# An attention and FFN kernel: the first norm's statistics finished for two tiles at a time on GpSimd, and the query's features laid out by halves of the heads

## The chip, the cores and the metric

The kernel runs on one core of a Trainium2 chip. The time is the device time of one execution in microseconds (us), and the time of a kernel is the median of its runs. Engines: PE is TensorE (PEld its weight loads), DVE is VectorE, ACT is ScalarE, POOL is GpSimd, SP is SyncE, which here does nothing but issue DMAs. Lnnn is a line of the kernel before.

## The reference

```python
x = x + xattn(layernorm(x), ctx, ctx, Wq, bq, Wk, bk, Wv, bv, Wo, bo)   # x (8, 1024, 512), ctx (8, 64, 512)
x = x + ffn(layernorm(x), w_freq_real, w_freq_imag, bias)

def xattn(query, key, value, ...):        # 16 heads of 32
    q = query @ Wq.T + bq;  k = key @ Wk.T + bk;  v = value @ Wv.T + bv
    scores = einsum('bqhd,bkhd->bhqk', q, k) / sqrt(32)
    out = einsum('bhqk,bkhd->bqhd', softmax(scores), v)
    return out @ Wo.T + bo

def ffn(x, w_real, w_imag, bias):
    return real(ifft(einsum('bnd,do->bno', fft(x), w_real + 1j * w_imag))) + bias
```

The norm subtracts the row's mean and divides by sqrt(variance + 1e-5). The FFN is linear, so the kernel works out one real 512 by 512 matrix for it at the start.

## The kernel before

**Set-up.** Up to about 85 us the keys, the values and the FFN's matrix are made. After that 64 tiles of 128 rows go through a software pipeline; a batch is 8 tiles (TPB = 8).

**Splitting.** Each operand of a product is kept as two fp16 parts, HIGH and LOW, and a product is three passes over them. So every product needs on its left side: the whole tile in fp32, its high half (ACT, `high`), the rest (`rest`: whole minus high, on POOL for n1, q and n2, on DVE for the attention's output and the probabilities), and one DMA transpose of both parts.

**A tile's way.** SP loads x (two tiles per DMA, into a ring of 12 slots of two tiles) -> DVE `stat1` (bn_stats) and `moments1` (bn_aggr) -> POOL `deviation1`, which makes `vareps`, `rstd` (a tensor_tensor with pow and the constant column `minus_half`) and `minus_mean` -> ACT `first_norm` and `n1_high` -> POOL `n1_rest` -> SP `turn_n1` -> PE `queries` -> DVE `take_q` -> ACT `q_high` -> POOL `q_rest` -> SP `turn_q` -> PE `scores` -> DVE `maximum`, `shift` -> ACT `exponentials`, `p_high` -> DVE `p_rest` -> SP `turn_p` -> PE `values` -> DVE `reciprocals`, `take_o` -> ACT `o_high` -> DVE `o_rest` -> SP `turn_o` -> PE `project` -> DVE `residual` (adds to the row to which POOL's `add_bo` has added a bias) -> DVE `stat2`, `moments2` -> POOL `deviation2` -> ACT `second_norm`, `n2_high` -> POOL `n2_rest` -> SP `turn_n2` -> PE `forward` -> DVE `result` (after POOL's `add_bias`) -> SP stores two tiles.

**What sets the order.** Each engine runs its instructions in program order. `staged` writes a step k out by hand as a list of (lag, stage): the stage is done for tile k - lag. A negative lag is work ahead of time. The lists:

```python
SP:   (-8, load), (8, store), (4, turn_o), (-4, turn_n1), (-1, turn_q), (6, turn_n2), (1, turn_p)
POOL: (7, n2_rest), (-4, n1_rest), (6, deviation2), (-2, add_bo), (-1, q_rest), (7, add_bias), (-6, deviation1)
DVE:  (-6, stat1), (8, result), (1, maximum), (1, shift), (3, reciprocals), (-2, take_q), (3, take_o), (4, o_rest),
      (5, residual), (-6, moments1), (1, p_rest), (5, stat2), (5, moments2)
ACT:  (-5, first_norm), (-1, place_keys), (1, exponentials), (1, p_high), (-5, n1_high), (6, second_norm), (6, n2_high), ...
PE:   (1, scores), (-2, queries), (3, values), (5, project), (7, forward)
```

`load` acts on even tiles and `store` on odd ones. Batches 1 to 6 run in a hardware loop whose body is 8 steps; there the values awaited are held in registers (`due(..., alone=True)`). The first steps and the last batch are written out.

**Names and lines.** L383 is the helper `rest` on POOL; L402, L405 and L415 are vareps, the pow and minus_mean of both norms; L430 `add_bias`, L442 `add_bo`; L817 `stat1`, L821 `moments1`, L789 `result`, L805 `maximum`, L672 the helper `rest` on DVE (`o_rest`), L839 `p_rest`; L333 load, L320 store, L348 `turn_o`; L1076 `forward`. `q_parts` is [P, 2, g, u, part, 32]: for each of 8 pairs g the heads g and g + 8 (u = 0 and 1) with both parts, which the transpose reads as one row of 1024.

Of the kernel before, what the change touches and what calls it, by code (L numbers as in the profile page):

```python
# [27 lines left out]
P = 128  # L28
# [20 lines left out]
def xattn_ffn_kernel(nc, x, ctx, Wq, bq, Wk, bk, Wv, bv, Wo, bo, w_real, w_imag, bias, cos_sin, identity, out):  # L49
# [21 lines left out]
    with stack:  # L71
# [22 lines left out]
        powers = sb("powers", [P, 8], F32)  # L94
        gains = sb("gains", [P, 3, 8], F32)
        factors = sb("factors", [P, 4], F32)
        minus_half = sb("minus_half", [P, 1], F32)
        wide = sb("wide", [P, C, D], F32)

        most = sb("most", [P, 2, HEADS], F32)  # L100
        per_sum = sb("per_sum", [P, 2, HEADS], F32)
        stats = sb("stats", [P, 2, 2, 6], F32)
        moments = sb("moments", [P, 2, 4, 2], F32)
        vareps = sb("vareps", [P, 2, 4], F32)
        rstd = sb("rstd", [P, 2, 4], F32)
        minus_mean = sb("minus_mean", [P, 2, 4], F32)


        early = ExitStack()
# [261 lines left out]
        @block.gpsimd  # L371
        def _(pool):
            pool.memset(minus_half[:], -0.5).then_inc(filled, 1)
            pool.memset(value_blocks[:].rearrange("p a b g w -> p (a b g w)").bitcast(F32), 0.0).then_inc(filled, 1)
            pool.memset(key_stack[:, 1].rearrange("p g n -> p (g n)").bitcast(F32), 0.0).then_inc(filled, 1)
            pool.wait_ge(filled, 3)
            for head in range(2):
                rows_of = slice(head * KEYS, head * KEYS + KEYS)
                pool.memset(value_blocks[rows_of, HIGH, :, :, 2 * HD + head:2 * HD + head + 1], 1.0).then_inc(ones_set, 1)
            pool.wait_ge(ones_set, 2)  # L380

            def rest(to, whole, high):
# [15 lines left out]
            def deviation(b, t, moments_made, sum_made, done, norm):  # L398

                slot = slice(t % 4, t % 4 + 1)  # L400
                due(pool, (moments_made, at(b, t) + 1), alone=True)
                pool.tensor_scalar(vareps[:, norm, slot], moments[:, norm, t % 4, 1:2], EPS, 2.0 ** (-2 * LN_GAIN),  # L402
                                   ALU.add, ALU.mult).then_inc(sum_made, 1)
                due(pool, (sum_made, at(b, t) + 1), alone=True)
                pool.tensor_tensor(rstd[:, norm, slot], vareps[:, norm, slot], minus_half[:], ALU.pow).then_inc(done, 1)  # L405
# [5 lines left out]
            def shift_of(b, t, deviation_made, done, norm):  # L411

                slot = slice(t % 4, t % 4 + 1)
                due(pool, (deviation_made, at(b, t) + 1), alone=True)
                pool.tensor_scalar(minus_mean[:, norm, slot], moments[:, norm, t % 4, 0:1], rstd[:, norm, slot], -1.0,  # L415
                                   ALU.mult, ALU.mult).then_inc(done, 1)

            def deviation1(b, t):
                deviation(b, t, x_moments, x_var_eps, x_rstd, 0)
                shift_of(b, t, x_rstd, x_shift, 0)  # L420

            def deviation2(b, t):
                deviation(b, t, x2_moments, x2_var_eps, x2_rstd, 1)
                shift_of(b, t, x2_rstd, x2_shift, 1)

            def add_bias(b, t):

                due(pool, (n2_made, at(b, t) + 1), alone=True)
                row = row_tile(b, t)
                pool.tensor_tensor(row, row, bias_rows[:], ALU.add).then_inc(x2b_made, 1)  # L430

            def n1_rest(b, t):
                due(pool, (n1_hi, at(b, t) + 1), alone=True)
                rest(n1_parts[:, t % 2, LOW], n1[:, t % 2], n1_parts[:, t % 2, HIGH]).then_inc(n1_lo, 1)

            def add_bo(b, t):

                if t == 0 and isinstance(b, int):
                    pool.wait_ge(rows_in, 32)
                due(pool, (n1_made, at(b, t) + 1), alone=True)  # L440
                row = row_tile(b, t)
                pool.tensor_tensor(row, row, bo_rows[:], ALU.add).then_inc(xb_made, 1)  # L442

            def q_rest(b, t):
                due(pool, (q_hi, at(b, t) + 1), alone=True)
                parts_of = q_parts[:, t % 2].rearrange("p g u a d -> p a u g d")
                rest(parts_of[:, LOW], q_sum[:, t % 2].rearrange("p (u g d) -> p u g d", u=2, d=HD),
                     parts_of[:, HIGH]).then_inc(q_lo, 1)
# [12 lines left out]
            step(0, -6)  # L461
            spectrum_rest(7)
            for k in range(-5, 0):
                step(0, k)
            for k in range(4):
                step(0, k)
            steps(pool, step, 4)

        @block.scalar
        def _(act):  # L470
# [73 lines left out]
            def first_norm(b, t):  # L544
                if t == 0 and isinstance(b, int):
                    act.wait_ge(g_made, 2 * C)
                due(act, (x_shift, at(b, t) + 1))
                due(act, (n1_lo, at(b, t) - 1))
                act.activation(n1[:, t % 2], row_tile(b, t), ACT.Identity, bias=minus_mean[:, 0, t % 4:t % 4 + 1],  # L549
                               scale=rstd[:, 0, t % 4:t % 4 + 1]).then_inc(n1_made, 1)  # L550

            def second_norm(b, t):
                due(act, (x2_shift, at(b, t) + 1))
                due(act, (n2_lo, at(b, t) - 1))
                act.activation(n2[:, t % 2], row_tile(b, t), ACT.Identity, bias=minus_mean[:, 1, t % 4:t % 4 + 1],
                               scale=rstd[:, 1, t % 4:t % 4 + 1]).then_inc(n2_made, 1)
# [105 lines left out]
        def _(dve):  # L662
# [469 lines left out]
```

## Time and profile before

| | |
|---|---|
| median of 3 runs | 755.85 us (755.44 to 758.63) |
| profiled execution | 755.07 us, its span 753.3 us |
| PE busy | 674.3 us, 90% |
| DVE busy | 617.7 us, 82% |
| POOL busy | 608.0 us, 81% |
| ACT busy | 431.2 us, 57% |
| packets of the DMA queue, share of 16 engines | 97.7% |
| mean granted clock of TensorE | 0.986 |

Busy time is summed by the profiler's spans, which can overlap a little; packets of the DMA engines overlap too, so their share can pass 100% in a stretch. A timeline's row gives start, duration, engine, line, operation, tile, and in brackets how long the engine sat idle before and what ended that.

### The profile page before, as it was taken

How to read it: one execution, taken by the hardware profiler on the slowest of the kernel's cores; microseconds unless marked ns; L12 is line 12 of the kernel's file. 1: busy time of each engine (PE TensorE's matmuls, PEld its weight loads, DVE VectorE, ACT ScalarE, POOL GpSimd, SP SyncE). 2: the span in 40 equal slices, each digit the busy share in tenths (PEclk: the TensorE clock that was granted, in tenths of full speed). 3: DMA queues.
4: the chain of work that ended last, by engine and by line, in shares of the span. 5: the costliest groups of instructions: out<-in, count | busy, mean ns of one | idle time of the engine just before them, and what ended most of it. 6: DMA issues, size and time to landing. Idle time of an engine off the chain costs nothing.

```text
span 753.3 us, 18810 instructions
## 1 busy us (share of the span) xinstructions
PE 674.3 (90%) x6332; PEld 361.0 (48%) x6332; DVE 617.7 (82%) x930; ACT 431.2 (57%) x581; POOL 608.0 (81%) x729
## 2 busy tenths in 40 slices
PE   5899766898989999999999999999999999999886
PEld 4788533444445444444444444444444444455432
DVE  2688659999998988888888888888888988889952
ACT  3453565656666665656566656565666666555521
POOL 3145788799998999999999999899989999995553
PEclk9999998999999999999999999999999999999998
DMA  9463599999999999999999999999999999999982
GB/s 274 176 167 114 105 173 174 194 185 215 217 202 219 211 211 213 210 214 216 215 209 214 207 205 213 209 211 218 213 212 208 203 210 217 185 199 190 176 168 84
DMA packets 427908, 147.91 MB, mean 196 GB/s; under 512 B 413792, under 2 KB 415456, under 8 KB 427744
## 3 DMA queue, kind: packets, MB, share of 16 engines
q1 hardware_dynamic: 427872, 147.44, 97.7%
q8 instruction: 21, 0.34, 0.2%
q14 instruction: 15, 0.12, 0.0%
HBM read 26.28 MB, written 16.78 MB: 57 GB/s over the span
## 4 chain that ended last, share of the span: by engine, by line
POOL 32%; PE 26%; issue 15%; DVE 11%; DMA 10%; ACT 3%; SPq 2%; POOLq 1%; DVEq 0%; ACTq 0%
POOL q_parts L383 8%; POOL n_parts L383 7%; PE ps_ffn L1076 7%; PE ps_proj L1065 7%; DMA n2T<-n_parts 7%; POOL rows L430 6%; PE ps_q L1040 6%; POOL rstd L405 4%; POOL vareps L402 2%; DVE most L805 2%; DMA oT<-o_parts 2%; PE ps_o L1053 2%; POOL rows L442 2%; PE ps_s L1027 1%; DVE shifted L811 1%
## 5 line engine op out<-in xcount | busy, mean ns | idle before, releaser
L1076 PE MATMUL ps_ffn<-ffn,n2T 128*128 128x512 f16 x768 | 178.4, 382 | 34.1 <-DMA n2T<-n_parts 33.2
L1040 PE MATMUL ps_q<-WqT,n1T 128*128 128x512 f16 x768 | 181.6, 387 | 2.4 <-DVE q_sum L799 2.4
L1065 PE MATMUL ps_proj<-WoT,oT 128*128 128x512 f16 x768 | 176.3, 379 | 8.2 <-DMA oT<-o_parts 8.2
L383 POOL TENSOR_TENSOR n_parts<-n,n_parts 128x512 f16<-128x512 f32 x128 | 149.7, 1187 | 16.9 <-ACT n_parts L474 15.8
L1076 PEld LDWEIGHTS ps_ffn<-ffn,n2T 128*128 128x128 f16 x768 | 71.1, 98 | 139.7 <-DMA n2T<-n_parts 48.0
L549 ACT ACTIVATE n<-rows,minus_mean,rstd 128x512 f32 (+1 forms) x64 | 52.0, 813 | 148.7 <-POOL minus_mean L415 148.6
L575 ACT ACTIVATE prob<-shifted,factors 128x1024 f32<-128x1024 f32 x64 | 73.4, 1148 | 85.9 <-DVE shifted L811 85.9
L383 POOL TENSOR_TENSOR q_parts<-q_sum,q_parts 128x512 f16<-128x512 f32 x64 | 119.0, 1860 | 0.0
L1040 PEld LDWEIGHTS ps_q<-WqT,n1T 128*128 128x128 f16 x768 | 71.1, 99 | 85.5 <-issue 9.6
L1065 PEld LDWEIGHTS ps_proj<-WoT,oT 128*128 128x128 f16 x768 | 70.6, 98 | 85.3 <-DMA oT<-o_parts 6.3
L839 DVE SCALAR_TENSOR_TENSOR prob_parts<-prob,prob_parts 128x1024 f16<-128x1024 f32 x64 | 89.3, 1395 | 3.0 <-ACT prob_parts L581 2.9
L405 POOL TENSOR_TENSOR rstd<-vareps,minus_half 128x1 f32<-128x1 f32 x128 | 72.4, 566 | 18.3 <-POOL vareps L402 3.1
L430 POOL TENSOR_TENSOR rows<-rows,bias_rows 128x512 f32 (+1 forms) x64 | 85.8, 1341 | 0.0
L789 DVE SCALAR_TENSOR_TENSOR rows<-ps_ffn,factors,rows 128x512 f32 (+1 forms) x64 | 47.8, 747 | 46.2 <-POOL rows L430 32.2
L474 ACT ACTIVATE n_parts<-n 128x512 f16<-128x512 f32 x128 | 79.6, 622 | 6.8 <-DMA n1T<-n_parts 4.1
L442 POOL TENSOR_TENSOR rows<-rows,bo_rows 128x512 f32 (+1 forms) x64 | 81.0, 1266 | 0.1
L811 DVE TENSOR_TENSOR shifted<-ps_s,most 128x1024 f32<-128x1024 f32 x64 | 78.4, 1225 | 2.7
L805 DVE TENSOR_REDUCE most<-ps_s 128x16 f32<-128x1024 f32 x64 | 77.7, 1214 | 2.6 <-PE ps_s L1027 2.6
L851 DVE SCALAR_TENSOR_TENSOR rows<-ps_proj,factors,rows 128x512 f32 (+1 forms) x64 | 48.0, 750 | 26.6 <-PE ps_proj L1065 26.3
L581 ACT ACTIVATE prob_parts<-prob 128x1024 f16<-128x1024 f32 x64 | 67.6, 1057 | 3.0
L415 POOL TENSOR_SCALAR minus_mean<-moments,rstd 128x1 f32<-128x1 f32 x128 | 47.3, 370 | 19.6 <-POOL rstd L405 16.4
L1053 PEld LDWEIGHTS ps_o<-value_blocks,probT 128*128 128x128 f16 x1536 | 55.0, 97 | 14.6 <-DMA probT<-prob_parts 0.3
(132 smaller groups left out, 841.3 us busy)
## 6 DMA issues: line engine op xcount, KB each, us to landing
rows<-in_x_dram SPq DMA_DIRECT2D x32, 512.0 KB, 4.3
out_dram<-rows SPq DMA_DIRECT2D x32, 512.0 KB, 3.6
key_stack<-ffn SPq DMA_DIRECT2D x12, 128.0 KB, 2.7
raw<-in_ctx_dram SPq DMA_DIRECT2D x1, 1024.0 KB, 6.2
raw<-in_L_xattn_Wk_dram SPq DMA_DIRECT2D x4, 256.0 KB, 7.6
raw<-in_L_xattn_Wv_dram SPq DMA_DIRECT2D x1, 1024.0 KB, 10.4
wide<-cos_sin_dram SPq DMA_DIRECT2D x1, 1024.0 KB, 12.6
raw<-n_L_ffn_w_freq_real_dram SPq DMA_DIRECT2D x2, 512.0 KB, 9.4
```

The lines of the kernel that those rows point to most:

```text
L383: return pool.tensor_tensor(to, whole, high, ALU.subtract)
L405: pool.tensor_tensor(rstd[:, norm, slot], vareps[:, norm, slot], minus_half[:], ALU.pow).then_inc(done, 1)
L430: pool.tensor_tensor(row, row, bias_rows[:], ALU.add).then_inc(x2b_made, 1)
L442: pool.tensor_tensor(row, row, bo_rows[:], ALU.add).then_inc(xb_made, 1)
L474: return act.activation(to, whole, ACT.Copy)
L575: act.activation(prob[:], shifted[:].rearrange("p h n -> p (h n)"), ACT.Exp, scale=factors[:, SCORES:SCORES + 1]).then_inc(p_made, 1)
L805: dve.tensor_reduce(most[:, t % 2], scores, AX.X, ALU.max).then_inc(s_max, 1)
L811: dve.tensor_tensor(shifted[:], scores, most[:, t % 2].unsqueeze(2).to_broadcast([P, HEADS, KEYS]), ALU.subtract).then_inc(s_shifted, 1)
L839: dve.scalar_tensor_tensor(out=prob_parts[:, t % 2, LOW], in0=prob[:], scalar=2.0 ** P_GAIN, in1=prob_parts[:, t % 2, HIGH], op0=ALU.mult, ...
L1040: last = pe.matmul(ps_q[:], n1T[:, t % 2, left, c], WqT[:, right, :, c, :], start=(c == 0 and i == 0), stop=(c == C - 1 and i == 2))
L1065: last = pe.matmul(ps_proj[:], oT[:, t % 2, left, c], WoT[:, right, :, c, :], start=(c == 0 and i == 0), stop=(c == C - 1 and i == 2))
L1076: last = pe.matmul(ps_ffn[:], n2T[:, t % 2, left, c], ffn[:, right, c], start=(c == 0 and i == 0), stop=(c == C - 1 and i == 2))
```

## The change

`deviation1` for the first norm works once for two tiles, when the second one's moments are there: vareps of both, minus the mean of both (as a tensor_scalar of its own that waits for nothing), the pow over two numbers, and a product of two numbers that makes minus_mean. Its lag goes from -6 to -7, and so do the lags of `stat1` and `moments1` on DVE, which get one more step at the start (`step(0, -7)`). The load's lag stays at -8. The small tiles hold 8 tiles' numbers and no longer 4. `first_norm` on ACT awaits the pair. `deviation2` is written out as it was.

The rows of Wq and bq are laid out ahead of the run so that `q_sum` holds the heads in the order g, u in which `q_parts` has them. `q_high` and `q_rest` then walk over 16 heads at one stride, where they had walked over u, then g.

```diff
-        minus_half = sb("minus_half", [P, 1], F32)
+        minus_half = sb("minus_half", [P, 2], F32)
...
-        moments = sb("moments", [P, 2, 4, 2], F32)
+        moments = sb("moments", [P, 2, TPB, 2], F32)
...
             def deviation1(b, t):
-                deviation(b, t, x_moments, x_var_eps, x_rstd, 0)
-                shift_of(b, t, x_rstd, x_shift, 0)
...
+                if t % 2 == 1:
+                    both = slice(t % TPB - 1, t % TPB + 1)
+                    due(pool, (x_moments, at(b, t) + 1), alone=True)
+                    pool.tensor_scalar(vareps[:, 0, both], moments[:, 0, both, 1], EPS, 2.0 ** (-2 * LN_GAIN),
+                                       ALU.add, ALU.mult).then_inc(x_var_eps, 1)
+                    pool.tensor_scalar(minus_mean[:, 0, both], moments[:, 0, both, 0], -1.0, None,
+                                       ALU.mult).then_inc(x_var_eps, 1)
+                    due(pool, (x_var_eps, 2 * rounds(b, t) + 2), alone=True)
+                    pool.tensor_tensor(rstd[:, 0, both], vareps[:, 0, both], minus_half[:], ALU.pow).then_inc(x_rstd, 1)
+                    due(pool, (x_rstd, rounds(b, t) + 1), alone=True)
+                    pool.tensor_tensor(minus_mean[:, 0, both], minus_mean[:, 0, both], rstd[:, 0, both],
+                                       ALU.mult).then_inc(x_shift, 1)
...
-                parts_of = q_parts[:, t % 2].rearrange("p g u a d -> p a u g d")
-                rest(parts_of[:, LOW], q_sum[:, t % 2].rearrange("p (u g d) -> p u g d", u=2, d=HD),
+                parts_of = q_parts[:, t % 2].rearrange("p g u a d -> p a (g u) d")
+                rest(parts_of[:, LOW], q_sum[:, t % 2].rearrange("p (h d) -> p h d", d=HD),
                      parts_of[:, HIGH]).then_inc(q_lo, 1)
...
             step = staged((7, n2_rest), (-4, n1_rest), (6, deviation2), (-2, add_bo), (-1, q_rest), (7, add_bias),
-                          (-6, deviation1))
+                          (-7, deviation1))
...
-                due(act, (x_shift, at(b, t) + 1))
+                due(act, (x_shift, rounds(b, t) + 1))
...
-                high(q_parts[:, t % 2, :, :, HIGH].rearrange("p g u d -> p u g d"),
-                     q_sum[:, t % 2].rearrange("p (u g d) -> p u g d", u=2, d=HD)).then_inc(q_hi, 1)
+                high(q_parts[:, t % 2, :, :, HIGH].rearrange("p g u d -> p (g u) d"),
+                     q_sum[:, t % 2].rearrange("p (h d) -> p h d", d=HD)).then_inc(q_hi, 1)
...
-            step = staged((-6, stat1), (8, result), (1, maximum), (1, shift), (3, reciprocals), (-2, take_q),
-                          (3, take_o), (4, o_rest), (5, residual), (-6, moments1), (1, p_rest), (5, stat2),
+            step = staged((-7, stat1), (8, result), (1, maximum), (1, shift), (3, reciprocals), (-2, take_q),
+                          (3, take_o), (4, o_rest), (5, residual), (-7, moments1), (1, p_rest), (5, stat2),
                           (5, moments2))
...
             spread_values()
+            step(0, -7)
             step(0, -6)
...
+    by_half = _np.arange(inputs["L0_xattn_bq"].size).reshape(2, 8, -1).transpose(1, 0, 2).ravel()
     for name in _INS:
-        given(f"in_{name}_dram", _np.ascontiguousarray(inputs[name]))
+        laid = inputs[name][by_half] if name in ("L0_xattn_Wq", "L0_xattn_bq") else inputs[name]
+        given(f"in_{name}_dram", _np.ascontiguousarray(laid))
```

## Rows read from the trace of the kernel before

**Rows 1.** The page: busy time by engine, and the chain that ended last.
```profile
PE 674.3 (90%) x6332; PEld 361.0 (48%) x6332; DVE 617.7 (82%) x930; ACT 431.2 (57%) x581; POOL 608.0 (81%) x729
...
POOL 32%; PE 26%; issue 15%; DVE 11%; DMA 10%; ACT 3%; SPq 2%; POOLq 1%; DVEq 0%; ACTq 0%
```

**Rows 2.** Timeline of POOL, two tiles: start us, us, engine, line, operation.
```profile
301.93 2.13 POOL L383 TENSOR_TENSOR q_parts<-q_sum,q_parts 128x512 f16<-128x512 f32 x1
...
305.38 0.19 POOL L402 TENSOR_SCALAR vareps<-moments 128x1 f32<-128x1 f32 x1
305.72 0.55 POOL L405 TENSOR_TENSOR rstd<-vareps,minus_half 128x1 f32<-128x1 f32 x1
306.44 0.27 POOL L415 TENSOR_SCALAR minus_mean<-moments,rstd 128x1 f32<-128x1 f32 x1 [0.17 <-POOL rstd L405]
306.66 2.28 POOL L383 TENSOR_TENSOR n_parts<-n,n_parts 128x512 f16<-128x512 f32 x2
309.03 0.19 POOL L402 TENSOR_SCALAR vareps<-moments 128x1 f32<-128x1 f32 x1
...
321.93 2.13 POOL L383 TENSOR_TENSOR q_parts<-q_sum,q_parts 128x512 f16<-128x512 f32 x1
```

**Rows 3.** The tile q_parts, 300 to 400 us: ns min/median/max, first and last start.
```profile
L383 POOL TENSOR_TENSOR q_parts<-q_sum,q_parts x10: 2134/2138/2146, 301.9 to 391.2; 128x512 f16<-128x512 f32 x10
```

**Rows 4.** Waits of 300 to 450 us: us in total, times, longest; SP's last.
```profile
DVE rows L789 <- POOL rows L430: 10.8, 15, 0.9
...
PE ps_ffn L1076 <- DMA n2T<-n_parts: 8.8, 15, 0.9
...
SPq L196 <- POOL n_parts L383: 8.8, 15, 0.9
```

**Rows 5.** Timeline of PE in the tail.
```profile
668.19 2.75 PE L1076 MATMUL ps_ffn<-ffn,n2T 128*128 128x512 f16 x12
...
686.60 2.75 PE L1076 MATMUL ps_ffn<-ffn,n2T 128*128 128x512 f16 x12
```

**Rows 6.** Timeline of SP's queue, the same two tiles as rows 2.
```profile
302.03 0.35 SPq L333 DMA_DIRECT2D rows<-in_x_dram  x1
...
312.38 1.54 SPq L348 DMA_TRANSPOSE oT<-o_parts  x1
...
321.88 0.47 SPq L333 DMA_DIRECT2D rows<-in_x_dram  x1
```

**Rows 7.** Timeline of SP's queue, four of the five loads from 160 to 243 us.
```profile
161.97 0.78 SPq L333 DMA_DIRECT2D rows<-in_x_dram  x1
...
183.46 0.35 SPq L333 DMA_DIRECT2D rows<-in_x_dram  x1
...
202.39 0.69 SPq L333 DMA_DIRECT2D rows<-in_x_dram  x1
...
242.17 0.40 SPq L333 DMA_DIRECT2D rows<-in_x_dram  x1
```

**Rows 8.** The tile q_parts, 100 to 150 us.
```profile
L383 POOL TENSOR_TENSOR q_parts<-q_sum,q_parts x6: 1154/1156/1166, 102.4 to 141.8; 128x512 f16<-128x512 f32 x6
```

**Rows 9.** Timeline of DVE, the first of the same two tiles.
```profile
301.75 1.30 DVE L839 SCALAR_TENSOR_TENSOR prob_parts<-prob,prob_parts 128x1024 f16<-128x1024 f32 x1
...
303.89 0.69 DVE L817 BATCH_NORM_STATS2 stats<-rows 128x6 f32 x1
305.39 0.75 DVE L789 SCALAR_TENSOR_TENSOR rows<-ps_ffn,factors,rows 128x512 f32 x1 [0.81 <-POOL rows L430]
...
309.79 0.68 DVE L672 TENSOR_TENSOR o_parts<-o_rows,o_parts 128x512 f16<-128x512 f32 x1
```

**Rows 10.** The tile rows on SP's queue, 300 to 400 us: issue to landing.
```profile
DMA to landing us min/median/max: 3.2/4.0/4.4
```

**Rows 11.** Timelines of SP's queue and DVE at DVE's step 1.
```profile
98.44 0.34 SPq L333 DMA_DIRECT2D rows<-in_x_dram  x1
...
101.10 1.23 DVE L805 TENSOR_REDUCE most<-ps_s 128x16 f32<-128x1024 f32 x1 [2.59 <-PE ps_s L1027]
```

More of the change, by code:

```diff
@@ L102, in xattn_ffn_kernel @@
         stats = sb("stats", [P, 2, 2, 6], F32)
-        moments = sb("moments", [P, 2, 4, 2], F32)
-        vareps = sb("vareps", [P, 2, 4], F32)
-        rstd = sb("rstd", [P, 2, 4], F32)
-        minus_mean = sb("minus_mean", [P, 2, 4], F32)
+        moments = sb("moments", [P, 2, TPB, 2], F32)
+        vareps = sb("vareps", [P, 2, TPB], F32)
+        rstd = sb("rstd", [P, 2, TPB], F32)
+        minus_mean = sb("minus_mean", [P, 2, TPB], F32)
         early = ExitStack()
@@ L396, in spectrum_rest, with deviation2 @@
                      spectra[:, n % 2, HIGH, n // 2].bitcast(F32)).then_inc(g_lo, 1)
[L398 to L405, printed above, removed]
+            def deviation2(b, t):
+                slot = slice(t % TPB, t % TPB + 1)
+                due(pool, (x2_moments, at(b, t) + 1), alone=True)
+                pool.tensor_scalar(vareps[:, 1, slot], moments[:, 1, slot, 1], EPS, 2.0 ** (-2 * LN_GAIN),
+                                   ALU.add, ALU.mult).then_inc(x2_var_eps, 1)
+                due(pool, (x2_var_eps, at(b, t) + 1), alone=True)
+                pool.tensor_tensor(rstd[:, 1, slot], vareps[:, 1, slot], minus_half[:, 0:1], ALU.pow).then_inc(x2_rstd, 1)
+                due(pool, (x2_rstd, at(b, t) + 1), alone=True)
+                pool.tensor_scalar(minus_mean[:, 1, slot], moments[:, 1, slot, 0], rstd[:, 1, slot], -1.0,
+                                   ALU.mult, ALU.mult).then_inc(x2_shift, 1)
             def n2_rest(b, t):
@@ L409, in n2_rest @@
                 rest(n2_parts[:, t % 2, LOW], n2[:, t % 2], n2_parts[:, t % 2, HIGH]).then_inc(n2_lo, 1)
[L411 to L416, printed above, removed]
-            def deviation1(b, t):
-                deviation(b, t, x_moments, x_var_eps, x_rstd, 0)
-                shift_of(b, t, x_rstd, x_shift, 0)
-            def deviation2(b, t):
-                deviation(b, t, x2_moments, x2_var_eps, x2_rstd, 1)
-                shift_of(b, t, x2_rstd, x2_shift, 1)
+            def deviation1(b, t):
+                if t % 2 == 1:
[10 more added lines that the diff above has]
+                                       ALU.mult).then_inc(x_shift, 1)
             def add_bias(b, t):
@@ L546, in first_norm @@
                     act.wait_ge(g_made, 2 * C)
-                due(act, (x_shift, at(b, t) + 1))
+                due(act, (x_shift, rounds(b, t) + 1))
                 due(act, (n1_lo, at(b, t) - 1))
-                act.activation(n1[:, t % 2], row_tile(b, t), ACT.Identity, bias=minus_mean[:, 0, t % 4:t % 4 + 1],
-                               scale=rstd[:, 0, t % 4:t % 4 + 1]).then_inc(n1_made, 1)
+                act.activation(n1[:, t % 2], row_tile(b, t), ACT.Identity, bias=minus_mean[:, 0, t % TPB:t % TPB + 1],
+                               scale=rstd[:, 0, t % TPB:t % TPB + 1]).then_inc(n1_made, 1)
             def second_norm(b, t):
@@ L554, in second_norm @@
                 due(act, (n2_lo, at(b, t) - 1))
-                act.activation(n2[:, t % 2], row_tile(b, t), ACT.Identity, bias=minus_mean[:, 1, t % 4:t % 4 + 1],
-                               scale=rstd[:, 1, t % 4:t % 4 + 1]).then_inc(n2_made, 1)
+                act.activation(n2[:, t % 2], row_tile(b, t), ACT.Identity, bias=minus_mean[:, 1, t % TPB:t % TPB + 1],
+                               scale=rstd[:, 1, t % TPB:t % TPB + 1]).then_inc(n2_made, 1)
             def n2_high(b, t):
@@ L820, in moments1 @@
                 due(dve, (x_stats, at(b, t) + 1), alone=True)
-                dve.bn_aggr(moments[:, 0, t % 4], stats[:, 0, t % 2]).then_inc(x_moments, 1)
+                dve.bn_aggr(moments[:, 0, t % TPB], stats[:, 0, t % 2]).then_inc(x_moments, 1)
             def reciprocals(b, t):
@@ L859, in moments2 @@
                 due(dve, (x2_stats, at(b, t) + 1), alone=True)
-                dve.bn_aggr(moments[:, 1, t % 4], stats[:, 1, t % 2]).then_inc(x2_moments, 1)
-            step = staged((-6, stat1), (8, result), (1, maximum), (1, shift), (3, reciprocals), (-2, take_q),
-                          (3, take_o), (4, o_rest), (5, residual), (-6, moments1), (1, p_rest), (5, stat2),
+                dve.bn_aggr(moments[:, 1, t % TPB], stats[:, 1, t % 2]).then_inc(x2_moments, 1)
+            step = staged((-7, stat1), (8, result), (1, maximum), (1, shift), (3, reciprocals), (-2, take_q),
+                          (3, take_o), (4, o_rest), (5, residual), (-7, moments1), (1, p_rest), (5, stat2),
                           (5, moments2))
```

## The prediction

> **What bounds the kernel now.** I read the page first: GpSimd (POOL) and TensorE (PE) are both near full (81 and 90%), and the chain that ended last is 32% POOL [rows 1]. No one engine stands out, so the question is which wait ends last inside a tile. 64 tiles go by; from about 150 us to 655 us they go at an even pace, about 50 tiles. In the timeline of POOL one pair of tiles lasts from one `q_rest` to the second after it, 301.93 to 321.93 us, and between them stand hardly any gaps other than POOL waiting for its own last result [rows 2]. Ten `q_rest` in a row start between 301.9 and 391.2 us: 89.3 / 9 = 9.92 us a tile [rows 3]. That is the period to beat.
>
> Who waits for POOL? The waits of 300 to 450 us (15 tiles) say: DVE's `result` for POOL's `add_bias` (10.8 us), SP's queue for POOL's rest (8.8 us, 0.59 a tile), PE's last product for the transpose of n2 (8.8 us, 0.59 a tile), which follows from POOL's rest [rows 4]. So POOL is first, and two others are close behind.
> - PE: in the tail, where POOL has no first-norm statistics any more, the forward product of one tile starts at 668.19 us, that of the second after it at 686.60: 9.2 us a tile [rows 5]. That is PE's floor.
> - SP and the DMA engines: each tile has five transposes, and a load or a store of two tiles' rows. Between two loads lie 302.03 to 321.88, 19.85 us for two tiles [rows 6]; less the wait of 2 x 0.59 the queue itself takes 18.7, or 9.34 a tile. But earlier, where the list of SP's waits is empty (150 to 190 us), the loads stand at 161.97, 183.46, 202.39 and 242.17: 80.2 / 8 = 10.03 a tile when the queue is always busy, with single pairs from 18.9 to 21.5 [rows 7]. So its floor lies somewhere in 9.34 to 10.03.
>
> **The change, part by part.**
>
> *Statistics on POOL.* Before, one tile costs vareps, pow and minus_mean with a wait for POOL's own result between each: from the start at 305.38 to the next instruction at 306.66 is 1.28 us, and 0.09 before it [rows 2]: 1.37, or 2.74 a pair. After, a pair costs one such chain; an extra tensor_scalar that waits for nothing (0.20, as vareps at 305.38, 0.19); and a pow over two numbers. No row has such a pow. Below, it is as long as now (0.55); above, the second number costs what pow costs over a tensor_scalar, 0.55 - 0.19 = 0.36 more. I take half, 0.18, for want of a nearer row. So 1.37 + 0.20 + 0.18 = 1.75 (1.57 to 1.93) a pair, and POOL saves 1.0 (0.81 to 1.17) a pair, 0.5 a tile. POOL alone would go at 9.92 - 0.5 = 9.4.
>
> The gaps count here as much as the busy time: the three instructions last 0.19 + 0.55 + 0.27 = 1.01, but occupy 1.37 of the engine. By the Trainium skill (Perfetto Trace Analysis, GPSIMD Engine Instruction) a GpSimd span should be timed from start to start, not by its reported duration; by durations alone the saving would be about 0.3 us a tile.
>
> *The query's layout.* `q_rest` lasts 2.14 us where the other two rests of 512 numbers last 2.28 together [rows 2, 3], and it is the one whose pattern the change flattens, so it looks as if 1 us a tile lay there. It doesn't: between 100 and 150 us the same instruction with the same pattern takes 1.15 to 1.17 [rows 8]. In the even stretch it coincides with DVE's `p_rest`, which starts at 301.75 [rows 9]. What is long is the meeting, not the pattern. ACT and the transpose have as many numbers to move as before, and ACT is the idlest engine (57%) [rows 1]. I cost this part at nothing on POOL, ACT and in the transpose; the permuted Wq and bq are laid out ahead of the run. The bounds are nothing and, should the flat pattern also shorten the meeting, all of 2.14 - 1.16 = 0.98 a tile on POOL; I take nothing, since the row clear of DVE shows a pattern that costs nothing. At the other end the sum below would not move, because the queue is next.
>
> The Trainium skill (GPSIMD Engine Reference, Specifications) says that GpSimd shares its SBUF interfaces with VectorE and contends with DVE instructions that have two SBUF inputs; `p_rest` reads `prob` and `prob_parts`, so the trace agrees (2.14 beside it, 1.16 clear of it). By a reading that puts the 0.98 down to the pattern, another 50 x 0.98 us of POOL's time would go.
>
> *Statistics on DVE one step earlier.* `stat1` and `moments1` go from lag -6 to -7; the load stays at -8. Same work, other place. Now the load is two steps ahead of the first `stat1` that reads it; after, one. And SP runs nearly a step behind DVE: the load of SP's step 22 is issued at 302.03, and DVE begins its step 23 at 303.89 [rows 6, 9]. Loads and stores land 3.2 to 4.4 us after their issue, 4.0 in the middle [rows 10], so a load at about 306.0. The new wait therefore stops DVE for about 2.1 us at the head of every second step. Queued behind it on DVE are `result`, `maximum`, `shift`, `take_q`, `take_o`, `o_rest`, `residual`. Most of that is covered: DVE now idles 0.81 there for `add_bias`; POOL uses the second norm's moments, which stand ahead of 303.89 on DVE, only at 309.03 [rows 2, 9], 5.1 us later. The tight cover is `o_rest`: it would end 0.61 (stat1) + 5.08 (305.39 to 310.47) = 5.7 after the load has landed [rows 9] (`o_rest` starts at 309.79 and lasts 0.68). Its transpose is issued now at 312.38, 10.35 after the load [rows 6]; 4.0 + 0.15 + 5.7 + 0.15 = 10.0. Cover left: 0.35 us. And that makes a loop for two tiles: load, DVE, turn_o, the rest of the queue to the next load (312.38 to 321.88, 9.5, or 8.9 without a wait for POOL): 18.9 to 19.5, and up to 20.5 with the slowest landing (4.4) and with 0.6 of contention in DVE: 9.45 to 10.25 a tile.
>
> *At the start.* Tile 8 is loaded at 98.44 and would be wanted by DVE's step 1, whose `maximum` starts at 101.10, after a wait for PE's scores [rows 11]; after, it can't start before 98.44 + 4.0 + 0.6 = 103.0. That is 2 us late on a stretch where each engine waits for the next in turn; none to 2.6 of it is kept; I take 2. The extra early step of `stat1` puts 0.69 us [rows 9] and its `moments1` ahead of DVE's last spectrum; it moves work, and adds none.
>
> *Sum.* POOL would allow 9.4 a tile, PE 9.2, the queue 9.34 to 10.03, the loop 9.45 to 10.25. I take 9.8, on the upper side of the middle, since 10.03 was measured with a queue that never waits, which is just what a faster POOL makes of it. 50 x (9.92 - 9.8) = 6 us less, 2 more at the start: 755.07 - 4 = 751.1 in the profiled execution. The median of the runs is 0.8 above it; I say 751.
>
> **Rivals.**
> 1. *POOL's saving comes through.* The queue keeps to 9.34 and the loop to its low end: 9.45 a tile, 50 x 0.47 = 23.5 less: 732. For it: transposes issued after a pause go no slower than the pairs of 18.9. Against: 10.03 over eight tiles. Chance 0.15, from 728 to 744.
> 2. *The queue takes all of it.* It stays at 9.92 to 10.0; POOL merely idles more. With the start's loss: 755 to 758. For it: SP without waits between 150 and 190 us, at 10.03. Chance 0.24.
> 3. *Slower: the load's wait.* Where load to `o_rest` exceeds 10.35 us, SP waits at turn_o, all behind it too, and each pair grows. It decides once landing plus contention adds 0.35 to the middle case; at the loop's upper end, 10.25 a tile, 50 x 0.33 = 16.5 more and 2 at the start: 773; for half of that, 764. Chance 0.18.
> 4. *Forecast*: 9.7 to 9.9 a tile, 745 to 755. Chance 0.43.
>
> What the change says, it does: the pair's work is once per two tiles by the code; that isn't in question.
>
> **From these to the numbers.** Less than about 0.5% (3.8 us) can't be told from no change here. Faster by over that (below 752.1): rival 1 and a bit over half of the forecast case, 0.42. Within it: the rest of that case and rival 2, 0.39. Slower: rival 3 and the edge of rival 2, 0.19. The range leaves out the best half of rival 1 and the worst half of rival 3: 737 to 765. The likeliest case's own range is 745 to 755.
>
> **What would show it.** Pow of two numbers at 0.55 to 0.91 once a pair; POOL gaps of some tenths a tile for ACT's halves; `q_rest` still near 2.1 wherever it meets `p_rest`; DVE idle for 1.5 to 2.5 us ahead of `stat1`, every second step, ended by the load; SP's waits for POOL gone, and either none or waits for `o_parts` in their place. It is wrong if `q_rest` falls to 1.2 beside `p_rest`, if SP's step goes under 9.5, or if DVE is ready for the load later than it lands.

## The result, and the profile after

| | before | after |
|---|---|---|
| median | 756.75 us (4 runs) | 747.31 us (4 runs, 746.7 to 749.59) |
| ratio, 95% interval | | 0.988, 0.985 to 0.991 |
| profiled execution, its span | 755.07, 753.3 | 747.91, 746.1 |

On another chip the changed kernel came out at 0.990 (0.988 to 0.992). So it is 1.0 to 1.2% faster. The page after: busy time, and the chain that ended last. Lines of the kernel move by up to 4: L820 is `stat1`, L842 `p_rest`, L675 `o_rest`, L433 `add_bias`, L1080 `forward`. Of the transposes, L341 is `turn_n1`, L306 `turn_q`, L355 `turn_p`, L348 `turn_o` and L312 `turn_n2`; L196 is the line of the helper that waits for semaphores.

```profile
PE 675.9 (91%) x6332; PEld 361.5 (48%) x6332; DVE 627.5 (84%) x930; ACT 428.8 (57%) x581; POOL 579.5 (78%) x665
...
SPq 22%; PE 22%; DVE 18%; DMA 15%; issue 12%; POOL 8%; ACT 3%; DVEq 1%; POOLq 0%; ACTq 0%
DMA rows<-in_x_dram 6%; PE ps_ffn L1080 6%; SPq L355 6%; PE ps_proj L1069 5%; PE ps_q L1044 5%; DMA n2T<-n_parts 5%; SPq L341 4%; SPq L348 4%; DVE o_parts L675 4%; SPq L306 4%; DVE most L808 3%; SPq L312 3%; POOL n_parts L383 2%; DMA raw<-in_L_xattn_Wv_dram 1%; DVE rows L792 1%
```

POOL's share of the chain fell from 32% [rows 1] to 8%, and the load is one of the three largest entries by line, with 6%. The starts of the forward products tell where the time went. Timeline of PE after, the first, the 16th and the 46th of the 64 (a row can be cut at the end of the stretch shown, so go by its start):

```profile
155.29 1.02 PE L1080 MATMUL ps_ffn<-ffn,n2T 128*128 128x512 f16 x4 [1.06 <-DMA n2T<-n_parts]
...
301.88 1.47 PE L1080 MATMUL ps_ffn<-ffn,n2T 128*128 128x512 f16 x6 [0.26 <-DMA n2T<-n_parts]
...
590.79 1.47 PE L1080 MATMUL ps_ffn<-ffn,n2T 128*128 128x512 f16 x6
```

Before, the same three start at 152.82, 301.40 and 599.33. So the start loses 2.5 us; the first 15 tiles gain 2.0; the next 30 gain 9.0 (297.9 to 288.9 us, 9.93 to 9.63 us a tile); from the 46th to the end 1.4 are lost again. Together 7.2 us, which is the difference of the two profiled executions. Nearly all of the gain comes from the middle. The loss at the end isn't a sure effect of the change: from the 46th tile to the end of the span it is 154.0 us before, 155.3 here and 150.1 in a second profile of the changed kernel (e12 below).

The first ten tiles, to about 254 us, gain nothing: 9.89 us a tile before, 9.88 after. The 2.0 us of the first 15 tiles lie in the last five of them, and the gain spreads over some 35 tiles, not over the 50 of the prediction.

Timeline of POOL after, from one `q_rest` into the next step. The step is one that makes the pair's statistics:

```profile
359.19 1.16 POOL L383 TENSOR_TENSOR q_parts<-q_sum,q_parts 128x512 f16<-128x512 f32 x1
360.31 1.77 POOL L433 TENSOR_TENSOR rows<-rows,bias_rows 128x512 f32 x1
362.16 1.05 POOL L419 TENSOR_SCALAR vareps<-moments 128x2 f32<-128x2 f32 x1
363.29 0.23 POOL L421 TENSOR_SCALAR minus_mean<-moments 128x2 f32<-128x2 f32 x1
363.66 0.72 POOL L424 TENSOR_TENSOR rstd<-vareps,minus_half 128x2 f32<-128x2 f32 x1
364.53 0.20 POOL L426 TENSOR_TENSOR minus_mean<-minus_mean,rstd 128x2 f32<-128x2 f32 x1
364.68 2.27 POOL L383 TENSOR_TENSOR n_parts<-n,n_parts 128x512 f16<-128x512 f32 x2
```

The pow over two numbers takes 0.72 us (0.55 for one, [rows 2]). The chain occupies 2.52 us here, since vareps took 1.05. At 343.90 in the same trace vareps takes 0.19, and the chain 1.66 us, with the gap ahead 1.75. And `q_rest`, 2.14 before [rows 3], takes 1.16 here. It doesn't always: over 300 to 450 us its mean is 1.27, and in e12, the same kernel once more, 1.47. DVE at the same time:

```profile
360.26 0.68 DVE L675 TENSOR_TENSOR o_parts<-o_rows,o_parts 128x512 f16<-128x512 f32 x1
...
361.61 1.55 DVE L842 SCALAR_TENSOR_TENSOR prob_parts<-prob,prob_parts 128x1024 f16<-128x1024 f32 x1
...
364.95 0.69 DVE L820 BATCH_NORM_STATS2 stats<-rows 128x6 f32 x1 [0.91 <-DMA rows<-in_x_dram]
```

`o_rest` and `p_rest`, the two that take one SBUF tile from another, now meet `add_bias` (1.77, not 1.26) and the small vareps; `q_rest` here meets neither. The meeting has moved, and `stat1` waits for its load. DVE pays too. Its groups of 300 to 450 us (count, busy us and mean ns, idle us):

```profile
L842 DVE SCALAR_TENSOR_TENSOR prob_parts<-prob,prob_parts 128x1024 f16<-128x1024 f32 x16 | 23.2, 1453 | 0.0
L675 DVE TENSOR_TENSOR o_parts<-o_rows,o_parts 128x512 f16<-128x512 f32 x16 | 17.8, 1110 | 0.0
```

Before, the two take 1.34 and 0.68 us in the mean. So about 0.55 us a tile of DVE's time is new, at the same work.

The waits of 300 to 450 us after, SP's last:

```profile
DVE stats L820 <- DMA rows<-in_x_dram: 7.2, 6, 2.0
...
PE ps_ffn L1080 <- DMA n2T<-n_parts: 4.1, 9, 1.0
POOL vareps L419 <- DVE moments L824: 2.9, 2, 1.5
...
POOL n_parts L383 <- ACT n_parts L477: 2.5, 6, 0.7
...
SPq L196 <- DVE o_parts L675: 6.8, 8, 1.1
SPq L196 <- POOL n_parts L383: 0.7, 3, 0.3
```

Against [rows 4]: nobody waits long for POOL's `add_bias` or rests any more (SP 0.7, not 8.8), PE waits half as long for n2T, and new are, among others, the waits of DVE for the load (1.2 us in the mean of six), of SP for `o_rest` and of POOL for DVE and ACT.

At the start, DVE's step 1:

```profile
103.80 0.69 DVE L820 BATCH_NORM_STATS2 stats<-rows 128x6 f32<-128x512 f32 x1 [4.99 <-DMA rows<-in_x_dram]
104.41 1.21 DVE L808 TENSOR_REDUCE most<-ps_s 128x16 f32<-128x1024 f32 x1
```

`maximum` starts at 104.41 (105.27 in e12), where it stood at 101.10 [rows 11]; 103.0 was forecast.

### The profile page after: what moved, and what is told of

Its sections match the earlier page's. It is cut to its first block, busy times and chain, and to the rows that moved or that the text cites. A ratio compares the mean times of both kernels' runs of the same rounds, so it can differ in the third digit from the quotient of the medians.

```text
span 746.1 us, 18717 instructions
## 1 busy us (share of the span) xinstructions
PE 675.9 (91%) x6332; PEld 361.5 (48%) x6332; DVE 627.5 (84%) x930; ACT 428.8 (57%) x581; POOL 579.5 (78%) x665
## 4 chain that ended last, share of the span: by engine, by line
SPq 22%; PE 22%; DVE 18%; DMA 15%; issue 12%; POOL 8%; ACT 3%; DVEq 1%; POOLq 0%; ACTq 0%
DMA rows<-in_x_dram 6%; PE ps_ffn L1080 6%; SPq L355 6%; PE ps_proj L1069 5%; PE ps_q L1044 5%; DMA n2T<-n_parts 5%; SPq L341 4%; SPq L348 4%; DVE o_parts L675 4%; SPq L306 4%; DVE most L808 3%; SPq L312 3%; POOL n_parts L383 2%; DMA raw<-in_L_xattn_Wv_dram 1%; DVE rows L792 1%
## 5 line engine op out<-in xcount | busy, mean ns | idle before, releaser
L1080 PE MATMUL ps_ffn<-ffn,n2T 128*128 128x512 f16 x768 | 178.4, 382 | 23.8 <-DMA n2T<-n_parts 21.4
L383 POOL TENSOR_TENSOR n_parts<-n,n_parts 128x512 f16<-128x512 f32 x128 | 155.2, 1229 | 42.5 <-ACT n_parts L477 42.5
L1080 PEld LDWEIGHTS ps_ffn<-ffn,n2T 128*128 128x128 f16 x768 | 71.2, 98 | 129.4 <-DMA n2T<-n_parts 38.9
L433 POOL TENSOR_TENSOR rows<-rows,bias_rows 128x512 f32 (+1 forms) x64 | 113.3, 1770 | 0.0
L842 DVE SCALAR_TENSOR_TENSOR prob_parts<-prob,prob_parts 128x1024 f16<-128x1024 f32 x64 | 92.1, 1440 | 4.2 <-ACT prob_parts L584 4.2
L445 POOL TENSOR_TENSOR rows<-rows,bo_rows 128x512 f32 (+1 forms) x64 | 83.5, 1305 | 0.6 <-issue 0.2
L383 POOL TENSOR_TENSOR q_parts<-q_sum,q_parts 128x512 f16<-128x512 f32 x64 | 82.9, 1295 | 0.0
L820 DVE BATCH_NORM_STATS2 stats<-rows 128x6 f32 (+1 forms) x64 | 44.2, 691 | 39.3 <-DMA rows<-in_x_dram 36.0
L552 ACT ACTIVATE n<-rows,minus_mean,rstd 128x512 f32 (+1 forms) x64 | 51.6, 806 | 33.1 <-POOL minus_mean L426 33.0
L675 DVE TENSOR_TENSOR o_parts<-o_rows,o_parts 128x512 f16<-128x512 f32 x64 | 63.8, 997 | 0.0
L558 ACT ACTIVATE n<-rows,minus_mean,rstd 128x512 f32 (+1 forms) x64 | 51.2, 800 | 19.8 <-POOL minus_mean L407 19.8
```

The source lines that it names most:

```text
L675: return dve.tensor_tensor(to, whole, high, ALU.subtract)
L842: dve.scalar_tensor_tensor(out=prob_parts[:, t % 2, LOW], in0=prob[:], scalar=2.0 ** P_GAIN, in1=prob_parts[:, t % 2, HIGH], op0=ALU.mult, ...
L1080: last = pe.matmul(ps_ffn[:], n2T[:, t % 2, left, c], ffn[:, right, c], start=(c == 0 and i == 0), stop=(c == C - 1 and i == 2))
```

## The experiments

"First" is the start of the first forward product, "a tile" the mean from the 16th to the 46th, both from PE's timeline of one profiled execution. Each ratio is to runs of the kernel before on the same chip (medians 756.75 for the changed kernel, 754.4 for e1 to e4, 754.9 for e5 to e8, 753.8 for e9 to e12).

| kernel | median | ratio to before (95%) | first | a tile |
|---|---|---|---|---|
| before | 756.75 | | 152.8 | 9.93 |
| changed | 747.31 | 0.988 (0.985 to 0.991) | 155.3 | 9.63 |
| e1 layout only | 754.83 | 1.000 (0.998 to 1.003) | 151.5 | 9.94 |
| e2 statistics only | 745.76 | 0.989 (0.986 to 0.992) | 157.4 | 9.63 |
| e3 lags only | 767.62 | 1.017 (1.012 to 1.022) | 158.1 | 10.14 |
| e4 changed, stat1 late | 743.20 | 0.985 (0.979 to 0.991) | 152.6 | 9.64 |
| e5 before, p_rest with one SBUF input | 734.77 | 0.973 (0.971 to 0.976) | 153.3 | 9.47 |
| e6 = e4 without add_bo | 737.31 | 0.976 (0.971 to 0.980) | 154.3 | 9.42 |
| e7 = e4 with small stores | 739.38 | 0.979 (0.978 to 0.981) | 153.5 | 9.63 |
| e8 = e4 with both | 719.57 | 0.953 (0.951 to 0.955) | 151.9 | 9.19 |
| e9 = e3, stat1 late | 758.44 | 1.006 (1.004 to 1.009) | 152.5 | 10.01 |
| e10 = e4, p_rest with one SBUF input | 736.23 | 0.976 (0.974 to 0.978) | 154.8 | 9.46 |
| e11 = e4 again | 744.86 | 0.988 (0.986 to 0.990) | 152.1 | 9.67 |
| e12 changed again | 746.42 | 0.990 (0.988 to 0.992) | 156.8 | 9.67 |

### Which part of the change

**e1**, the layout alone:

```diff
-                parts_of = q_parts[:, t % 2].rearrange("p g u a d -> p a u g d")
+                parts_of = q_parts[:, t % 2].rearrange("p g u a d -> p a (g u) d")
...
-                high(q_parts[:, t % 2, :, :, HIGH].rearrange("p g u d -> p u g d"),
+                high(q_parts[:, t % 2, :, :, HIGH].rearrange("p g u d -> p (g u) d"),
```

> Only the heads' layout of the query is changed (Wq, bq, q_high, q_rest), nothing of the statistics. Meeting theory: q_rest stays at 2.1 us in the even stretch, since it still meets DVE's p_rest, and the time is that of the kernel before, 756 us (754.5 to 758). Pattern theory (the 1.16 us of q_rest in the changed kernel come from the flat pattern): q_rest falls to 1.16 us here too, POOL's step shortens by about 1 us to some 9.0, the period falls to about 9.65 us a tile and the time to 742 to 748 us.

**e2**, the changed kernel with these lines, Wq and bq as they were:

> The changed kernel with the old layout of the query. Meeting theory: same as the changed kernel, 747 us (745.5 to 749.5), period 9.64, and q_rest at 1.16 us in the even stretch although its pattern is the old one, because it meets o_rest and no longer p_rest. Pattern theory: q_rest back at 2.1 us and the time at 752 to 756 us.

The tile q_parts of 300 to 400 us, in e1 and then in e2:

```profile
L383 POOL TENSOR_TENSOR q_parts<-q_sum,q_parts x10: 2135/2137/2143, 301.7 to 391.0; 128x512 f16<-128x512 f32 x10
```
```profile
L383 POOL TENSOR_TENSOR q_parts<-q_sum,q_parts x11: 1152/1162/1615, 303.3 to 398.7; 128x512 f16<-128x512 f32 x11
```

The flat pattern has the long `q_rest`, the old pattern the short one. The 1.16 us in the changed kernel would have been easy to take for the layout's doing. The layout is worth nothing (1.000); e2 is the changed kernel in time and pace. One point of the expectation was off: the short `q_rest` is not one that meets `o_rest`, but one that meets neither of DVE's two.

**e3**, the lags alone, the statistics still tile by tile (and the small tiles of 8):

```diff
-            step = staged((-6, stat1), (8, result), (1, maximum), (1, shift), (3, reciprocals), (-2, take_q),
-                          (3, take_o), (4, o_rest), (5, residual), (-6, moments1), (1, p_rest), (5, stat2),
+            step = staged((-7, stat1), (8, result), (1, maximum), (1, shift), (3, reciprocals), (-2, take_q),
+                          (3, take_o), (4, o_rest), (5, residual), (-7, moments1), (1, p_rest), (5, stat2),
...
-                          (-6, deviation1))
+                          (-7, deviation1))
```

> The kernel before with stat1, moments1 and deviation1 one step earlier (lag -7, the extra step at the start, small tiles of 8), still tile by tile: no work of POOL is saved. My theory: POOL keeps its 9.9 us a tile, the load's wait on DVE is covered, and only the start is lost: the first forward product at about 155.3 us as in the changed kernel (152.8 before), time 758 to 760 us. Rival, the load's wait costs in the even stretch too: 10.0 to 10.2 us a tile, 764 to 772 us.

The rival won: 767.6 us, 1.7% slower, where my theory had 758 to 760. The waits of DVE, then groups of POOL, 300 to 450 us:

```profile
DVE stats L818 <- DMA rows<-in_x_dram: 14.2, 7, 2.2
```
```profile
L383 POOL TENSOR_TENSOR q_parts<-q_sum,q_parts 128x512 f16<-128x512 f32 x15 | 27.8, 1856 | 0.0
L430 POOL TENSOR_TENSOR rows<-rows,bias_rows 128x512 f32 x15 | 26.9, 1793 | 0.0
L442 POOL TENSOR_TENSOR rows<-rows,bo_rows 128x512 f32 x14 | 18.8, 1341 | 0.1
...
L415 POOL TENSOR_SCALAR minus_mean<-moments,rstd 128x1 f32<-128x1 f32 x30 | 10.6, 355 | 5.1 <-POOL rstd L405 5.1
```

The DVE wait is up to 2.2 us, and POOL is still full: its gaps are the ones it has for itself. What grew is its instructions. Against their times clear of DVE (1.16 for a rest, 1.265 for a bias, 0.27 for minus_mean) the excess, in the order of the rows, is 15 x 0.70 + 15 x 0.53 + 14 x 0.08 + 30 x 0.09 = 22 us over the 14.8 tiles of the stretch, 1.5 us a tile. In e1 (as in the kernel before) it is 15 x 0.98 + 31 x 0.13 = 18.7 us over 15.1 tiles, 1.24. The difference, 0.25, is about the 0.20 that the period grew. POOL waits for no other engine here, so the wait does cost, but not by way of `o_rest` and the queue: it moves DVE's two-input instructions to where POOL loses more.

**e9** puts `stat1` behind `o_rest` in e3, so that the load has 5 us more:

```diff
-            step = staged((-7, stat1), (8, result), (1, maximum), (1, shift), (3, reciprocals), (-2, take_q),
-                          (3, take_o), (4, o_rest), (5, residual), (-7, moments1), (1, p_rest), (5, stat2),
+            step = staged((8, result), (1, maximum), (1, shift), (3, reciprocals), (-2, take_q),
+                          (3, take_o), (4, o_rest), (-7, stat1), (5, residual), (-7, moments1), (1, p_rest), (5, stat2),
```

> The kernel with only the lags changed (767.6 us, 10.13 a tile), and stat1 behind o_rest. If the load's wait at the head of DVE's step is what made it slow (by where it moves DVE's two-input instructions against POOL's), both losses go: first forward product at about 152.5 us, 9.93 a tile, time 753 to 757 us. If the earlier lag itself costs, it stays over 10.0 a tile and at 762 us or more.

In between: the start comes back in full (152.5), the period to 10.01 and not to 9.93. POOL's groups:

```profile
L383 POOL TENSOR_TENSOR q_parts<-q_sum,q_parts 128x512 f16<-128x512 f32 x15 | 24.2, 1612 | 0.0
...
L402 POOL TENSOR_SCALAR vareps<-moments 128x1 f32<-128x1 f32 x30 | 18.5, 618 | 2.7
```

With no wait for the load the excess is 15 x 0.45 + 30 x 0.43 = 19.7 us over 15 tiles, 1.31 a tile. Of the losses of e3, then, the start (5.6 us) and 30 tiles' share of 0.13 us are the wait's; the last 0.08 us a tile come with the moved statistics themselves, by the lag or by `stat1`'s new place. Neither expectation was met. What DVE pays is plain here: `p_rest` takes 2.07 us each time, and DVE is busy for 146.2 of the 150 us.

### What the load's wait costs the changed kernel

**e4** has the same edit as e9, in the changed kernel.

> The changed kernel with stat1 put behind o_rest in DVE's step (it was the step's first instruction), so that the load has 5 us more. Load theory (the wait for the load holds o_rest and so the queue, and costs the start 2.5 us): DVE waits for the load no more, SP no longer waits for o_parts, the first forward product is back at about 153 us, the period falls from 9.64 to about 9.5; time 737 to 742 us. Queue theory (the transposes alone set 9.64): the start comes back, the period stays; 744 to 746 us. If neither counts: 747 us.

The first forward product is back at 152.6 and in its repeat 152.1 (changed: 155.3, 156.8, and 157.4 in e2). In e6, e7 and e10, with `stat1` late too, it stands at 153.5 to 154.8, so a single start is sure to about 1 us only. The period did not move: 9.64 and 9.67. Taking the load's wait out of the loop through load, `o_rest` and `turn_o` gains nothing in the even stretch: "the start comes back, the period stays". Its waits and groups of 300 to 450 us:

```profile
POOL vareps L419 <- DVE moments L824: 3.9, 6, 2.1
```
```profile
L383 POOL TENSOR_TENSOR n_parts<-n,n_parts 128x512 f16<-128x512 f32 x32 | 42.2, 1339 | 0.0
L433 POOL TENSOR_TENSOR rows<-rows,bias_rows 128x512 f32 x16 | 24.7, 1543 | 0.0
...
L419 POOL TENSOR_SCALAR vareps<-moments 128x2 f32<-128x2 f32 x8 | 8.1, 1012 | 4.1 <-DVE moments L824 3.9
```
```profile
L842 DVE SCALAR_TENSOR_TENSOR prob_parts<-prob,prob_parts 128x1024 f16<-128x1024 f32 x16 | 27.8, 1738 | 0.0
L675 DVE TENSOR_TENSOR o_parts<-o_rows,o_parts 128x512 f16<-128x512 f32 x15 | 19.4, 1292 | 0.0
```

POOL is as full as before, its rests of n at 1.34 and not 1.16: the excess over the clear times, worked out as in e3, is 1.4 us a tile, in the changed kernel 1.2. And DVE has the time of its wait filled again: it is busy for 145.4 of the 150 us, where it was 139.1 plus the wait of 7.2, since `p_rest` went from 1.45 to 1.74 us and `o_rest` from 1.11 to 1.29. So the edit took one wait away and added contention on both engines. That the loop had no part in the 9.63 of the changed kernel is therefore not shown. The pair on one chip:

> stat1 behind o_rest, once more beside the changed kernel on one chip: the start's 2.5 to 3 us and nothing in the even stretch, so 0.3 to 0.6% below the changed kernel, ratio to before 0.983 to 0.987.

> The changed kernel as it is, on the same chip as the last: ratio to before 0.987 to 0.990.

0.988 and 0.990, with intervals that overlap; on the earlier chips e4 was at 0.985 and the changed kernel at 0.988. e11 misses its expectation, 0.983 to 0.987. With `stat1` late the kernel is the fastest here that computes everything, by 0.2% beside the changed kernel on this chip (0.3% beside e2 on the earlier one), of which the profiles show the start; the timed runs of this pair alone don't separate the two.

### What holds 9.63

**e6** leaves out `add_bo` and its wait, so POOL has 1.27 us a tile less (the projection's bias is missing):

```diff
-(6, deviation2), (-2, add_bo), (-1, q_rest)
+(6, deviation2), (-1, q_rest)
...
-                due(dve, (xb_made, at(b, t) + 1))
```

> The kernel with stat1 behind o_rest (743.2 us, 9.62 a tile), with add_bo left out: the projection's bias isn't added, and POOL has 1.27 us a tile less to do; the queue has the same. POOL theory (POOL with its contention still sets 9.62): 9.2 to 9.35 a tile, PE's floor, time 723 to 732 us. Queue theory (the transposes, load and store set 9.62): 9.55 to 9.65 a tile and 739 to 744 us, with POOL idle for over 1 us a tile.

**e7** stores 64 of 512 columns:

```diff
-sp.dma_start(out_groups[b * GROUPS + group], rows[:, slot_of(b, group)])
+sp.dma_start(out_groups[b * GROUPS + group][:, :, 0:64], rows[:, slot_of(b, group), :, 0:64])
```

> The kernel with stat1 behind o_rest, whose stores write 64 of the 512 columns: 64 KB in place of 512 KB each, the rest of the output is not written; nothing else changes. Queue theory: the queue gets 0.8 to 1 us a tile pair lighter or more, 9.62 falls to 9.2 to 9.4 a tile, time 723 to 735 us. POOL theory: 9.55 to 9.65 a tile; time 738 to 743 us, SP waits for POOL's rests.

**e8** has both:

> Both of the last two cuts: no add_bo, and stores of 64 columns. If POOL and the queue hold the period together, only this one comes to PE's floor, 9.2 a tile and 721 to 727 us; if one of them alone holds it, this is no faster than the kernel with that one cut alone, within 3 us.

These are stairs. Lighter stores alone change the period by nothing (9.63): the queue doesn't hold it, and SP now waits for POOL and DVE. The waits of SP in e7:

```profile
SPq L196 <- POOL n_parts L383: 6.3, 9, 1.0
SPq L196 <- DVE o_parts L675: 4.6, 6, 1.1
```

POOL waits for others for 2.2 us in 150 there, and DVE for 0.7, busy for 145.4. POOL and VectorE, which lengthen each other's instructions, hold this pace together; which of the two would hold it alone, no run separates, since none lightens DVE and leaves the contention.

A lighter POOL alone gives 9.42, a sixth of the 1.27 taken from it. That is neither POOL's 9.2 to 9.35 nor the queue's 9.55 to 9.65 of the expectation. In e6 POOL idles for DVE's moments, 21.3 us in 150, and SP for n1's rest:

```profile
POOL vareps L419 <- DVE moments L824: 21.3, 8, 3.4
```
```profile
SPq L341 <- POOL n_parts L383: 9.6, 7, 1.7
```

Both together give 9.19, PE's floor from [rows 5]. The windows of e8 (stretch, its length, busy time of PE, PEld, DVE, ACT and POOL, granted clock, DMA share, GB/s), of which PE is busy all:

```profile
300.00:450.00 150.00, 150.00 (x1500) 76.28 (x1497) 140.36 (x214) 100.44 (x136) 120.21 (x150) 1.00 1.03 203
```

So the second limit, 9.42 to 9.47, is gone once the stores are light; the transfers have a part in it. That SP still waits 0.6 us a tile in e6 says that it isn't the queue's own work alone. PE is near its own floor there: busy for 148.7 of the 150 us in e6. Which loop takes the last 0.2 us a tile stays open.

### Contention by itself

**e5** is the kernel before, with one SBUF input for `p_rest` (the probabilities' low halves are wrong):

```diff
-                dve.scalar_tensor_tensor(out=prob_parts[:, t % 2, LOW], in0=prob[:], scalar=2.0 ** P_GAIN,
-                                         in1=prob_parts[:, t % 2, HIGH], op0=ALU.mult,
+                dve.scalar_tensor_tensor(out=prob_parts[:, t % 2, LOW].rearrange("p (u n) -> p u n", u=2),
+                                         in0=prob[:].rearrange("p (u n) -> p u n", u=2), scalar=2.0 ** P_GAIN,
+                                         in1=ps_spare[:].unsqueeze(1).to_broadcast([P, 2, D]), op0=ALU.mult,
```

> The kernel before, but p_rest subtracts a bank of PSUM (ps_spare) in place of the high half, so it has one SBUF input and no longer two; the low halves of the probabilities are wrong for it, everything else is as before. Contention theory (p_rest and POOL's instructions shut each other out, about 1 us a tile of POOL's time): q_rest at 1.16 us in the even stretch, POOL's 9.93 us a tile falls by up to 0.98 until PE or the queue holds it, 9.2 to 9.6 a tile, time 720 to 740 us. Without contention: q_rest stays at 2.1 us, 754 to 757 us.

2.7% faster with exactly the same instructions on POOL, more than twice what the change brought. POOL's groups in e5:

```profile
L430 POOL TENSOR_TENSOR rows<-rows,bias_rows 128x512 f32 x16 | 27.6, 1727 | 0.0
...
L383 POOL TENSOR_TENSOR q_parts<-q_sum,q_parts 128x512 f16<-128x512 f32 x16 | 18.6, 1162 | 0.0
```

`q_rest` is at 1.16; what remains is `o_rest` against `add_bias`, 0.46 us each time. The gain isn't DVE's own: `p_rest` went from 1.34 to 1.19 us, but `o_rest` from 0.68 to 0.84. By the excess (1.24 a tile before, 0.47 now) POOL's work lost 0.77 us a tile; POOL now waits 4.9 us in 150, 0.31 a tile, for DVE's moments, and the difference, 0.46, is what the period fell.

**e10** has the same edit on e4:

> The kernel with stat1 behind o_rest, and p_rest with one SBUF input (it subtracts a bank of PSUM in place of the high half, so the probabilities' low halves are wrong). Statistics in pairs and no contention from p_rest: POOL would need about 8.6 us a tile. Queue theory for what comes next: 9.4 to 9.5 a tile as with add_bo left out, 729 to 737 us, POOL idle about 1 us a tile; no gain over the kernel before without contention (734.8). If POOL were still first: below 9.35 a tile and under 727 us.

9.46, with POOL waiting 17.7 us in 150 for moments: at the second limit. e5, e6 and e10 come to it from three sides with very different amounts of POOL work (9.47, 9.42, 9.46), and PE is busy for 148.2 to 148.7 of the 150 us in each. That the three have one limit in common is likely by this, and not shown.

And in none of them do the first ten tiles go like the rest: 9.81 us a tile in e5, 9.87 in e6, 9.84 in e10 and 9.91 in e7, where the kernel before has 9.89. Only e8, with both cuts, has 9.59.

## Why the prediction was right or wrong

The sign and the range held: 751 us was forecast and 747.3 measured, 5 us less where 9.4 came. The point lay too high, and the mechanism behind it was in good part another. (By its own sum the point is 751.1 + 0.8 = 751.9, and the 732 of rival 1 leaves out the start's 2 us; neither changes a case.)

- **POOL as the bound of the kernel before: right.** In e5 and e3 POOL's list of work is the same, only its instructions get shorter or longer, and the time follows.
- **The pair's price on POOL: right**, 1.75 us forecast and 1.75 found clear of DVE (at 343.90); the pow of two at 0.72 between the bounds of 0.55 and 0.91.
- **The layout at nothing: right**, by e1. The reading of `q_rest` against `p_rest` is shown by e1, e2 and e5. By the Trainium skill (GPSIMD Engine Reference, Specifications) GpSimd contends with DVE instructions that have two SBUF inputs. e5 agrees: with one of the two inputs in PSUM, the 0.98 us are gone.
- **Contention as a constant: wrong, and not named in the sum.** "POOL alone would go at 9.92 - 0.5 = 9.4" kept the old meetings. They are 1.2 us a tile before, 1.2 in the changed kernel, 1.4 in e4 and 1.5 in e3: whatever moves DVE against POOL changes POOL's time by tenths. That the sum came out the same in the changed kernel was luck: `q_rest` lost most of its 0.98, `add_bias` gained 0.55 and vareps 0.3 a tile. And "At the other end the sum below would not move, because the queue is next" was wrong: e5 takes that 0.98 away, and the period falls to 9.47. In the changed kernel POOL also waits 2.9 + 2.5 us in 15.6 tiles for DVE and ACT, 0.35 a tile. 9.43 + 0.35 less 0.03 of contention is 9.75; 9.63 was measured, so the sum closes to 0.1.
- **The queue as what ends last: wrong in the even stretch.** "I take 9.8 ... since 10.03 was measured with a queue that never waits." The 10.03 comes from 160 to 243 us, and there the pace stays though POOL has less to do: the changed kernel's loads stand at 164.38 and 245.02, 10.08 a tile. It doesn't carry over to the later tiles, which go at 9.42 to 9.47 in e5, e6 and e10, near the low end, 9.34, that came from the even stretch. Why the first ten tiles are slower stays open; the transposes issued from 160 to 240 us take 1.66 us each in the mean before, those from 300 to 450 us 1.52. What holds 9.63 in e4 is POOL and VectorE with their contention, and not the queue (e7); in the changed kernel the load's wait may have a part besides. Rival 1, POOL's saving coming through at 9.45, was 0.18 a tile off; rival 2, no gain in the pace, is refuted for the even stretch and fits the first ten tiles.
- **The terms of the sum: two misses that offset each other.** 0.12 us a tile over 50 tiles was forecast, 6 us; the runs have 0.3 a tile over some 35, 11 us in all. The start was forecast at 2 us and took 2.5, 4.0 and 4.5 (changed, e12, e2). That the total lay near the forecast is in part luck.
- **The load's wait: its size was right in e3, its way was not.** It is 2.0 us in the mean there, every second step (2.1 was forecast), and 1.2 in the changed kernel. SP does wait for `o_parts` (6.8 us in 150), but taking the load's wait away (e4) leaves the period where it was, with more contention in its place. Rival 3, slower by the load's wait, came true in e3, where POOL's saving is absent: by contention, not by `turn_o`.

## What to carry to other kernels

Before a part is credited with an instruction that got shorter, make it alone: here the shorter instruction was due to a moved neighbour, and the part was worth nothing. Where GpSimd is the bound, count what it loses beside VectorE's instructions with two SBUF inputs as its own time, and expect every reordering on either engine to move that sum, and VectorE's too. Before a pace measured in one stretch is taken as a limit for another, see that the stretches go alike. And try a read of freshly loaded data late in an engine's step, not at its head; here that gave back what the earlier lag had cost the start, and nothing in the pace.

## What the runs showed that I had not expected

- Contention strikes a small instruction as hard as a large one: vareps, 0.19 us alone, takes 1.05 beside `p_rest` (e9: 0.62 in the mean of 30). VectorE pays as well: `p_rest` takes 2.07 us each time in e9 and 1.19 in e5, `o_rest` 0.68 before and 1.29 in e4.
- A kernel that leaves POOL's work as it is and changes one operand of VectorE from SBUF to PSUM gains 2.7%.
- Of POOL's 1.27 us for `add_bo`, only 0.2 a tile could be gained (e6), though POOL had hardly a wait; 0.45 with the stores cut too, down to PE's floor, where cutting the stores alone gained nothing.
